# GpSimd computes the low halves of eight weight pieces, and the units and low halves of a scale search

**Profile.** One profiled execution on the slowest core, in us unless ns is written; L12 is line 12 of the kernel. 1 busy time (PEld: TensorE's weight loads), 2 busy tenths in 40 slices (PEclk: granted clock), 3 DMA queues, 4 the chain that ended last, 5 costly groups with the idle time before them and its releaser, 6 DMA issues. The chain is left out here.

```text
span 1400.6 us, 14589 instructions; the slowest of 8 cores (1375.8 to 1400.6 us)
## 1 busy us (share of the span) xinstructions
PE 996.7 (71%) x4712; PEld 486.2 (35%) x4712; DVE 940.3 (67%) x1499; ACT 642.6 (46%) x1225; POOL 434.7 (31%) x377
## 2 busy tenths in 40 slices
PE   2467879885654877768997778889434868476668
PEld 0123334342221333323543334445233633244234
DVE  3757652665776698889686567777597877359430
ACT  2458653653653465546576444343123338433131
POOL 3511120220642344416452322100071059445000
PEclk9879987897878899988998989999867979778667
DMA  4500000000540000008400000000230024323000
GB/s 118 122 0 0 16 0 0 15 1 16 204 135 16 30 16 16 15 16 279 157 16 12 26 1 1 1 1 1 90 150 0 1 91 135 97 88 110 22 9 15
DMA packets 18829, 71.45 MB, mean 51 GB/s; under 512 B 2977, under 2 KB 4642, under 8 KB 15042
## 3 DMA queue, kind: packets, MB, share of 16 engines
q1 hardware_dynamic: 18754, 70.51, 15.9%
HBM read 69.98 MB, written 0.52 MB: 50 GB/s over the span
## 5 line engine op out<-in xcount | busy, mean ns | idle before, releaser
L278 POOL TENSOR_SCALAR ss_below<-ss_unit 128x1024 uint8<-128x1024 f32 x256 | 286.1, 1117 | 565.7 <-PE psum L301 498.7
L299 PE MATMUL psum<-ss_halves,ss_minus 128*128 128x512 f16 x1024 | 330.3, 406 | 121.8 <-ACT ss_error L331 101.8
L366 DVE TENSOR_REDUCE ss_errors<-ss_error 128x16 f32<-128x1024 f32 x256 | 300.4, 1211 | 51.8 <-ACT ss_error L331 46.6
L331 ACT ACTIVATE ss_error<-psum 128x512 f32<-128x512 f32 x512 | 277.8, 606 | 70.1 <-PE psum L301 52.1
L301 PE MATMUL psum<-ss_below,ss_add 128*128 128x512 fp8e4 x512 | 207.2, 405 | 0.0
L299 PEld LDWEIGHTS psum<-ss_halves,ss_minus 128*128 128x128 f16 x1024 | 94.5, 102 | 301.8 <-issue 223.4
L301 PEld LDWEIGHTS psum<-ss_below,ss_add 128*128 128x128 bf16 x512 | 52.8, 103 | 69.8 <-issue 16.2
L1680 PE MATMUL psum<-ident,qw_w 128*128 128x128 f32 x128 | 23.6, 352 | 48.3 <-DVE qw_w L1602 19.3
L1627 POOL TENSOR_SCALAR qw_clipped<-qw_level 128x2048 bf16<-128x2048 int8 x8 | 21.0, 2628 | 117.7 <-DVE qw_level L1649 117.6
L578 PE MATMUL psum<-gat_probs_t,gat_feat 128*64 128x512 f32 (+1 forms) x128 | 49.4, 535 | 11.0 <-ACT gat_sum_t L662 11.0
L1549 DVE MAX8 th_top<-th_work 128x8 f32<-128x512 f32 x80 | 54.8, 685 | 0.0
(11 more groups left out here) (410 smaller groups left out, 1894.7 us busy)
## 6 DMA issues: line engine op xcount, KB each, us to landing
ss_w<-in_w_quantised SPq DMA_DIRECT2D x16, 512.0 KB, 3.6
bf_whole<-in_d_w SPq DMA_DIRECT2D x8, 1024.0 KB, 8.1
qw_w<-in_w_quantised SPq DMA_DIRECT2D x8, 1024.0 KB, 15.5
lw_wq<-in_Wq SPq DMA_DIRECT2D x1, 4096.0 KB, 30.4
out_weights<-in_Wo SPq DMA_DIRECT2D x1, 4096.0 KB, 44.0
s_whole<-in_W0g SPq DMA_DIRECT2D x4, 1024.0 KB, 6.1
s_whole<-in_W1g SPq DMA_DIRECT2D x16, 256.0 KB, 2.7
lw_kcq<-in_w_kc_q SPq DMA_DIRECT2D x1, 3072.0 KB
```

The costliest lines, as they stand in the source:

```text
L278: self.nc.gpsimd.tensor_scalar(self.below[:, n % self.RING, :], self.unit[:, g % self.UNITS, :], -1.0 / (FIRST + s), QMAX, ALU.mult, ALU.a ...
L299: nc.tensor.matmul(acc, self.minus[:], self.halves[:, g % self.UNITS, half, at], start=(half == 0), stop=False)
L331: self.nc.scalar.activation(self.error[:, n % self.ERRORS, k * 512:(k + 1) * 512], self.psum[:, self.bank_of[2 * n + k], :], ACT.Square, b ...
L366: nc.vector.tensor_reduce(self.errors[:, g % 2, :, s], self.blocks(self.error[:, n % self.ERRORS, :]), AX.X, ALU.add).then_inc(self.summed, 1)
```

**Timings so far.**

- time, median of 3: 1391.61 us (1388.82 to 1394.79)
- profiled execution: 1402.42 us, span 1400.6 us
- busy in the span: PE 996.7 us (71%), DVE 940.3 us (67%), ACT 642.6 us (46%), POOL 434.7 us (31%)
- 300 to 420 us, of 120 us: PE 74.6, DVE 84.6, ACT 62.2, POOL 44.5; TensorE clock 0.79
- 420 to 560 us, of 140 us: PE 99.8, DVE 111.3, ACT 70.7, POOL 53.3; TensorE clock 0.88
- 700 to 850 us, of 150 us: PE 119.1, DVE 101.2, ACT 82.2, POOL 52.3; TensorE clock 0.90

**Task.**

```python
# layer 0, feed-forward: K_STEPS = 4 "thought" steps on the last row, then broadcast to all rows
thought = x_norm[:, -1, :] @ agg_w + agg_b
for _ in range(4):
    t = layer_norm(thought, pn_gamma, pn_beta)
    t = gelu(t @ d1_w + d1_b)                     # d1_w 512 x 2048
    thought = thought + (t @ d2_w + d2_b)         # d2_w 2048 x 512
out = layer_norm(x + sigmoid(x @ gate_w + gate_b) * (thought @ bc_w + bc_b))

# layer 1, feed-forward: weights are quantised first, by a search that needs only the weights
for each block of 64 weights wb:
    base = max(abs(wb)) / 15
    for s in linspace(0.4, 1.0, 16):
        scale = base * s
        err = sum((clip(round(wb / scale), -15, 15) * scale - wb) ** 2)   # keep the scale of the least err
```

**Patch.** The piece lows move from VectorE's program to GpSimd's, which now stops for four slots after each, as VectorE did. The multiplication that makes a tile's unit and the subtraction that makes its low half move to GpSimd too: the unit ahead of the rounding of shrink 10 of the tile before, the low half ahead of that of shrink 15. VectorE signals the reciprocal by a new semaphore. ScalarE's copy of the high half moves from slot 10 to slot 12.

```diff
--- before.py
+++ after.py
@@ -218,6 +218,7 @@
         self.loaded = [st.sem(f"ss_loaded{k}") for k in range(2)]
         self.own = st.sem("ss_own")
         self.absolute = st.sem("ss_absolute")
+        self.inverse_ready = st.sem("ss_inverse_ready")
         self.unit_ready = st.sem("ss_unit_ready")
         self.high_ready = st.sem("ss_high_ready")
         self.low_ready = st.sem("ss_low_ready")
@@ -269,10 +270,16 @@
             nc.gpsimd.memset(self.shrink[:, s:s + 1], self.shrinks[s])
             nc.gpsimd.tensor_scalar(self.add[:, s, :], self.ident[:], -SUBNORMAL * (FIRST + s), None, ALU.mult)
         nc.gpsimd.tensor_scalar(self.minus[:], self.ident[:], -1.0, None, ALU.mult).then_inc(self.consts, 1)
+        self.take_unit(pool, 0)
+        self.take_low(pool, 0)
 
     def pool_slot(self, pool, n):
         g, s = self.tile_and_shrink(n)
         if n < self.STEPS:
+            if s == 10 and g + 1 < self.GROUPS:
+                self.take_unit(pool, g + 1)
+            if s == 15 and g + 1 < self.GROUPS:
+                self.take_low(pool, g + 1)
             wait(pool, self.unit_ready, g + 1)
             wait(pool, self.differed, 2 * (n - self.RING + 1))
             self.nc.gpsimd.tensor_scalar(self.below[:, n % self.RING, :], self.unit[:, g % self.UNITS, :],
@@ -320,7 +327,7 @@
         g, at = i // SHRINKS, i % SHRINKS
         if at == 2 and 1 <= g < self.GROUPS - 1:
             self.take_absolute(act, g + 1)
-        if at == 10 and g + 1 < self.GROUPS:
+        if at == 12 and g + 1 < self.GROUPS:
             self.take_high(act, g + 1)
         n = i - self.SQUARE
         if not 0 <= n < self.STEPS:
@@ -339,23 +346,27 @@
         dve.wait_ge(self.absolute, g + 1)
         wt = self.blocks(self.wt[:, g % 2, :])
         chain.done(nc.vector.tensor_reduce(base, wt, AX.X, ALU.max))
+        wait(dve, self.unit_ready, g)
         chain.done(nc.vector.tensor_scalar(base, base, 1e-8, 1.0 / QMAX, ALU.max, ALU.mult))
         chain.done(nc.vector.tensor_scalar(self.runit[:], base, STEP, None, ALU.mult))
-        chain.done(nc.vector.reciprocal(self.runit[:], self.runit[:]))
-        nc.vector.tensor_tensor(self.blocks(self.unit[:, g % self.UNITS, :]), wt,
-                                self.runit[:].unsqueeze(2).broadcast_to([P, self.GB, BLOCK]),
-                                ALU.mult).then_inc(self.unit_ready, 1)
-
-    def take_low(self, dve, g):
+        nc.vector.reciprocal(self.runit[:], self.runit[:]).then_inc(self.inverse_ready, 1)
+
+    def take_unit(self, pool, g):
+        pool.wait_ge(self.inverse_ready, g + 1)
+        self.nc.gpsimd.tensor_tensor(self.blocks(self.unit[:, g % self.UNITS, :]), self.blocks(self.wt[:, g % 2, :]),
+                                     self.runit[:].unsqueeze(2).broadcast_to([P, self.GB, BLOCK]),
+                                     ALU.mult).then_inc(self.unit_ready, 1)
+
+    def take_low(self, pool, g):
         k = g % self.UNITS
-        dve.wait_ge(self.high_ready, g + 1)
-        self.nc.vector.tensor_tensor(self.halves[:, k, 1, :], self.unit[:, k, :], self.halves[:, k, 0, :],
+        pool.wait_ge(self.unit_ready, g + 1)
+        pool.wait_ge(self.high_ready, g + 1)
+        self.nc.gpsimd.tensor_tensor(self.halves[:, k, 1, :], self.unit[:, k, :], self.halves[:, k, 0, :],
                                      ALU.subtract).then_inc(self.low_ready, 1)
 
     def start_dve(self, dve):
         self.chain = Chain(dve, self.own)
         self.build_unit(dve, 0)
-        self.take_low(dve, 0)
 
     def dve_slot(self, dve, i):
         nc = self.nc
@@ -369,8 +380,6 @@
         g, at = i // SHRINKS, i % SHRINKS
         if at == 8 and g + 1 < self.GROUPS:
             self.build_unit(dve, g + 1)
-        if at == 12 and g + 1 < self.GROUPS:
-            self.take_low(dve, g + 1)
         if at == 5 and 1 <= g < self.GROUPS:
             self.choose(dve, g - 1)
 
@@ -907,7 +916,11 @@
                 nc.gpsimd.memset(all_ones[:], 1.0)
                 nc.gpsimd.memset(turned_parts[:], 0.0)
                 nc.gpsimd.memset(hidden_parts[:], 0.0).then_inc(filled, 1)
-                search.slots(search.pool_slot, pool, SLOTS)
+                for n, (_, high, low) in enumerate(pieces):
+                    pool.wait_ge(piece_high, n + 1)
+                    nc.gpsimd.tensor_tensor(low, whole[:, n % 2, :], high, ALU.subtract).then_inc(piece_low, 1)
+                    search.slots(search.pool_slot, pool, PIECE_SLOTS)
+                search.slots(search.pool_slot, pool, SLOTS - 2 * DC * PIECE_SLOTS)
 
             @block.tensor
             def _(pe):
@@ -1006,10 +1019,7 @@
             @block.vector
             def _(dve):
                 chain = Chain(dve, own)
-                for n, (_, high, low) in enumerate(pieces):
-                    dve.wait_ge(piece_high, n + 1)
-                    nc.vector.tensor_tensor(low, whole[:, n % 2, :], high, ALU.subtract).then_inc(piece_low, 1)
-                    search.slots(search.dve_slot, dve, PIECE_SLOTS)
+                search.slots(search.dve_slot, dve, 2 * DC * PIECE_SLOTS)
                 dve.wait_ge(loaded, 16 * LOADS)
                 dve.wait_ge(piece_low, 2 * DC)
                 for t in range(OT):
```

**Predicted.** No engine alone bounds the first 900 us; TensorE is busiest, VectorE close in the broadcast stage. Terms -19 + 15 = -4 us gave 1388 us, range 1372 to 1408; chances: faster by over 0.5% 0.38, within 0.32, slower 0.30.

**Outcome.** The edit cost 0.97% of the run time.

The changed kernel took 1405.7 us (median; 1401.46 to 1406.36) against 1391.61 us before: 1.0097 times the time, 95% interval 1.0072 to 1.0123, so about 14 us slower. Some executions on this chip run slower, at a lower granted clock on one die: the ratios in this document leave those out on both sides, the medians are of all executions.

A forecast was written before the change was run, and what follows sets the result against it.

The forecast's parts named there:

- The stretch of the pieces: Eight weight pieces: GpSimd near full, roundings late after each high half; half the pieces lose about 2.5 us each, +10 us.
- The gain elsewhere: Gap-filled stages outside the pieces: a third of VectorE's 44 us, -14 us; ScalarE's shorter waits for units, -5 us.
- mostly in the thought steps: Broadcast stage, where VectorE works in program order: most of the -14 us from VectorE's freed time was placed there.
- The opening stage: Unit, high half and low half come behind GpSimd's setup, 2.06 + 1.05 + 2.06 us: +5 us.
- Near full: Stretch of the pieces: GpSimd, busy 43 of 85 us, gets 33 us of piece lows and 8 us of tile work.
- The strongest way to the other side: GpSimd starves TensorE at each of 15 tiles, some 2 us, atop the 15 us, with half the gain: about 1412 us.
- The durations: On GpSimd: 2.06 us for half-width operations, 4.12 us per piece low, from its own 128x2048 subtraction; about 99 us in all.

**Why the prediction was wrong.**

For each step of the search GpSimd rounds an input into a ring of six, from which TensorE takes it. The main cause of the outcome is that GpSimd, in program order, now stops between batches of four roundings for each weight piece's low half, so that TensorE has none in hand while it subtracts. The stretch of the eight pieces grew from 65.4 to 93.3 us (mean of the cores), 27.9 us. That outweighs what was saved elsewhere. With GpSimd made to do four search steps ahead of the first piece, and all work unchanged, the stretch was 64.3 us and the kernel took 0.9877 times the time before.

- **The stretch of the pieces, forecast as +10 us.** This is the step that failed: the mechanism was named, but its term was mis-sized. The prediction said that after each high half TensorE gets a rounding only after 4.12 + 1.04 us, and in the turn shown by the trace TensorE stood idle for 5.3 us. But it charged only four of the eight pieces, since "half of the eight pieces were held by their loads or units anyway", and 2.5 us each. From one high half to the next there are seven turns. Before, only the fourth was long, 19.1 us, held by a unit and a load; it did not grow (16.9 us after), as the prediction assumed for such a piece. The other six grew from 7.7 to 12.7 us, 5.0 each: nearly the whole delay that it had reckoned. A wait for a load in the second turn, 2.3 us before and none after, covered only part of the delay there. Six times 5.0 less 2.2 is the 27.9 us.
- **Why a whole delay.** The new wait closes a chain: high half, low half, roundings, matmuls, squares, next high half. It took 13.16 us in the turn shown, and moving the piece lows alone gave turns of 12.6 to 12.9 us with no wait for loads behind the first piece. The clock is in it too. TensorE, idle for 5.3 us in the turn, ran at the lower of its two levels afterwards (1.2 GHz instead of 2.4; granted 0.50 from 388.0 to 390.5 us): two f16 matmuls took 1.06 us at 389.3 us, against 0.59 at 380.7 us, before the gap. The granted clock of the stretch fell from 0.81 to 0.74, and the same 168 matmuls were busy for 53.2 us instead of 45.8. The kernel before had such slow matmuls too (1.06 us at 374.6 us, after a wait of 3.5 us), and no run separates the clock's share of the 27.9 us.
- **The gain elsewhere, forecast as -19 us.** The direction was right and the size roughly so. In the two traces the stretches other than the opening and the pieces shrank by 19.9 us together, but that is one execution of each kernel. With the piece lows back on VectorE, and only the units and tile low halves on GpSimd, the kernel took 0.9922 times the time before (0.9887 to 0.9957), 10.9 us less; its first rounding came 3.5 us later, so by an estimate from these two the gain is some 14 us. Nor was it "mostly in the thought steps": of the 19.9 us, 4.8 came between the last piece and their end, the rest in the stretches ahead and behind. ScalarE's wait for units went from 30.4 to 5.1 us, as assumed. How much of the gain that wait holds, beside VectorE's free time, no run separated.
- **The opening stage, forecast as +5 us.** Too high: the first rounding started 2.2 us later. Between the end of GpSimd's setup, 22.2 us, and the start of the next stage, 24.9 us, the rows had 2.7 us of slack, which the prediction did not take off its 5.2 us. On the mean of the cores GpSimd ended this part at 24.7 us instead of 20.8, and the next stage began at 25.4 instead of 23.3. The 22.2 us were also the slowest core's alone: its last constant took 1.26 us beside VectorE's subtraction, against 0.53 on the seven others and on all cores after the change. The trace agrees here with the Trainium skill, "SBUF — State Buffer", section "SBUF: two separate sides", which says that VectorE and GpSimd share a pair of SBUF ports as an exclusive lock, held for a whole instruction.
- **"Near full" as the reason.** Wrong: GpSimd was busy for 64 of 97 us in the stretch. Run four search steps ahead of the pieces, it was busy for 58 of 66 us, fuller than that, and the loss was gone. It is in the main a matter of order and not of capacity.
- **The strongest way to the other side, starved at every tile, 1412 us.** Not what happened. With the tile work alone on GpSimd the kernel was faster, and on the slowest core of the changed kernel TensorE waited only 3.0 us in all for the tile low halves, and 9.7 us for roundings outside the stretch of the pieces, 5.2 of them just behind it. Its sum was wrong as well: 30 us for the tiles on top of the 15, less half of the 19, gives 1427 us; 1412 leaves the 15 out. So 1405.7 us, near 1412, does not speak for it.
- **The durations.** The unit took 1.90 us, the tile low half 2.15 and the piece low 4.07, against 2.06, 2.06 and 4.12 reckoned from GpSimd's own subtraction. The Trainium skill, "GPSIMD Engine Reference", section "Elementwise — side-by-side cycle accounting", gives 4.50 us for an addition of two f32 inputs with 2048 elements on GpSimd and 2.29 us on VectorE. VectorE's fastest piece low here took 2.28 us; GpSimd was somewhat faster than the page, in a subtraction whose second input is f16 and whose output is bf16.

The sum with the measured terms is 2.2 + 27.9 - 19.9 = 10.2 us by the mean of the cores in one execution each; the slowest core's medians differ by 14.1 us. With the gain of some 14 us it would be 16.

**What to carry to other kernels.**

When work moves to an engine that feeds a ring, where it stands in that engine's program can matter more than its duration. Here GpSimd's new wait was for ScalarE's high half, and ScalarE came to that only behind work that needed GpSimd's roundings; so the ring ran empty at each turn. Before pricing such a move by busy time, draw the loop of waits through the new instruction. If it closes, try letting the feeding engine run some entries ahead: here four search steps turned 1.0097 times into 0.9877, and one step only halved the loss of the stretch (78.8 us, between 65.4 and 93.3). When a term is scaled down because some turns are held by something else, count those turns in the trace: here it was one of seven.

**What the runs showed of the hardware.**

VectorE gave 68 us of work away but its busy time fell by only 40 us. Three groups of its other operations took 18 us more on the slowest cores, at the same counts; some of their instances, beside GpSimd's new ones, were stretched. Beside the piece low that starts at 382.68 us and takes 4.08, a 128x256 operation of VectorE, with a median of 0.425 us over its 16 instances, took 4.17 us and ended 0.3 us after GpSimd's piece low:

```profile
382.87 4.17 DVE L397 SCALAR_TENSOR_TENSOR ss_errors<-ss_errors,ss_shrink 128x256 f32<-128x256 f32 x1
...
387.07 0.42 DVE L399 TENSOR_REDUCE ss_best<-ss_errors 128x16 f32<-128x256 f32 x1
```

Reductions did not stretch: 1.21 us in the mean in both kernels. The longest instance of one of the attention's VectorE operations went from 1.52 to 2.61 us, and its 48 instances from 33.1 to 40.1 us together. This fits the exclusive lock that the Trainium skill, "SBUF — State Buffer", section "SBUF: two separate sides", states. That these stretched operations cost time at the end is not shown; the stretches that hold them got shorter all the same.
